# An attention and FFN layer: the shift's transpose moves to the scores' banks, and three stack loads move into the attention's program

### Which function is being tuned?

```python
Q = (x @ Wq).reshape(B, S, H, dk).transpose(0, 2, 1, 3)      # S 2048, H 16, dk 8
...
term1 = jnp.einsum('bhqd,bhkd->bhqk', Q, K)
term2 = jnp.einsum('bhqd,kd->bhqk', Q, r)
term3 = jnp.einsum('hd,bhkd->bhk', u, K)[:, :, None, :]
term4 = jnp.einsum('hd,kd->hk', v, r)[None, :, None, :]
scores = (term1 + term3 + _rel_shift(term2 + term4)) / jnp.sqrt(dk)
attn = jax.nn.softmax(scores, axis=-1)
out = jnp.einsum('bhqk,bhkd->bqhd', attn, V).reshape(B, S, H * dv)
...
x = _layernorm(x + out @ Wo + bo)
x = _layernorm(x + ffn(x))          # FP4-quantized gate, up and down
```

### What does the change do?

The transpose of the shift, its copy and its semaphores leave the slots of VectorE and go through the pieces' ring: a piece and a shift now count as uses of the same three banks, in one order, with one pair of semaphores. SyncE issues stack 0 in the first program, stacks 1 and 2 at the start of the attention's program, then the shift of unit 0, then stack 3.

```diff
-                    for u in range(STACKS):
-                        load_stack(sp, part_k, part_q, u, qst, kst, stack_in[u])
+                    load_stack(sp, part_k, part_q, 0, qst, kst, stack_in[0])
...
-    def turn_start(u):
-        return 10 * u - (u > 0)
-
     def half_use(u, i):
-        return turn_start(u) + i + (u > 0 and i >= SHIFT_AT)
-
-    def shift_use(u):
-        return turn_start(u + 1) + (SHIFT_AT if u + 1 < UNITS else 0)
+        return (EXTRA + 1) * u + i
...
+    SHIFT_AT = 3
+    before_shift = [pieces_by(u + 1, SHIFT_AT - 1) if u + 1 < UNITS else pieces_by(u, EXTRA) for u in range(UNITS)]
+
+    def shift_use(u):
+        return before_shift[u] + u
+
+    def piece_use(n):
+        return n + sum(first <= n for first in before_shift)
...
+                load_stack(sp, part_k, part_q, 1, qst, kst, stack_in[1])
+                load_stack(sp, part_k, part_q, 2, qst, kst, stack_in[2])
                 shift(0)
+                load_stack(sp, part_k, part_q, 3, qst, kst, stack_in[3])
...
                 def turn_shift(u):
-                    e = shift_use(u)
+                    m = shift_use(u)
                     pe.wait_ge(shift_done, u + 1)
-                    take_slot(e)
-                    pe.transpose(slot(e)[0:2 * TILES, 0:64].bitcast(BF16),
-                                 nhl[:, u, :, :].rearrange("p k y -> p (k y)"), eye) \
-                        .then_inc(slot_ready[e % SLOTS], 1)
+                    if m >= 3:
+                        pe.wait_ge(piece_taken, m - 2)
+                    pe.transpose(piece(m)[0:2 * TILES, 0:64].bitcast(BF16),
+                                 nhl[:, u, :, :].rearrange("p k y -> p (k y)"), eye).then_inc(piece_ready, 1)
...
-                    if n >= 3:
-                        pe.wait_ge(exp_done, n - 2)
-                    o = piece(n)
+                    m = piece_use(n)
+                    if m >= 3:
+                        pe.wait_ge(piece_taken, m - 2)
+                    o = piece(m)
...
                 def exps(n):
-                    act.wait_ge(score_ready, n + 1)
+                    m = piece_use(n)
+                    act.wait_ge(piece_ready, m + 1)
...
                 def copy_shift(u):
-                    e = shift_use(u)
-                    act.wait_ge(slot_ready[e % SLOTS], e // SLOTS + 1)
+                    m = shift_use(u)
+                    act.wait_ge(piece_ready, m + 1)
```

More of the change, by code:

```diff
@@ L403, in attention @@
     shift_kept = sem("shift_kept")
-    score_ready = sem("score_ready")
-    exp_done = sem("exp_done")
+    piece_ready = sem("piece_ready")
+    piece_taken = sem("piece_taken")
     masked = sem("masked")
@@ L423, in attention @@
     v_staged = sem("v_staged")
-    SHIFT_AT = 3
     EXTRA = 2 * TILES
-    def turn_start(u):
-        return 10 * u - (u > 0)
     def half_use(u, i):
-        return turn_start(u) + i + (u > 0 and i >= SHIFT_AT)
-    def shift_use(u):
-        return turn_start(u + 1) + (SHIFT_AT if u + 1 < UNITS else 0)
+        return (EXTRA + 1) * u + i
     FIRST_AT = 6
@@ L482, in shift @@
                     r = u % STACKS
-                    e = shift_use(u)
-                    sp.wait_ge(slot_taken[e % SLOTS], e // SLOTS + 1)
+                    sp.wait_ge(piece_taken, shift_use(u) + 1)
                     for v in range(2):
                         sp.dma_start(qst[SHIFT_ROW:SHIFT_ROW + 2, r, v, :], shT[:, u % 2, :]).then_inc(shift_in[r], 16)
+                load_stack(sp, part_k, part_q, 1, qst, kst, stack_in[1])
+                load_stack(sp, part_k, part_q, 2, qst, kst, stack_in[2])
                 shift(0)
+                load_stack(sp, part_k, part_q, 3, qst, kst, stack_in[3])
                 for u in range(UNITS):
@@ L492, in _ @@
                     if u + STACKS < UNITS:
-                        sp.wait_ge(score_ready, PIECES * (u + 1))
+                        sp.wait_ge(piece_ready, piece_use(PIECES * u + T) + 1)
                         load_stack(sp, part_k, part_q, u + STACKS, qst, kst, stack_in[u % STACKS])
@@ L581, in scores @@
                                                 skip_group_check=True)
-                    ins.then_inc(score_ready, 1)
+                    ins.then_inc(piece_ready, 1)
                 def values(n):
@@ L587, in values @@
                     g = n % ETS
-                    pe.wait_ge(exp_done, n + 1)
+                    pe.wait_ge(piece_taken, piece_use(n) + 1)
                     pe.wait_ge(masked, masked_by(n))
@@ L638, in exps @@
                 def exps(n):
-                    act.wait_ge(score_ready, n + 1)
+                    m = piece_use(n)
+                    act.wait_ge(piece_ready, m + 1)
                     if n >= ETS:
                         act.wait_ge(pv_done, n - ETS + 1)
-                    act.activation(et[:, n % ETS, :], piece(n), ACT.Exp, scale=SCALE).then_inc(exp_done, 1)
+                    act.activation(et[:, n % ETS, :], piece(m), ACT.Exp, scale=SCALE).then_inc(piece_taken, 1)
                 def copy_shift(u):
-                    e = shift_use(u)
-                    act.wait_ge(slot_ready[e % SLOTS], e // SLOTS + 1)
+                    m = shift_use(u)
+                    act.wait_ge(piece_ready, m + 1)
                     if u >= 2:
                         act.wait_ge(shift_in[(u - 2) % STACKS], 32 * ((u - 2) // STACKS + 1))
-                    act.copy(shT[:, u % 2, :], slot(e)[0:2 * TILES, 0:64].bitcast(BF16)) \
-                        .then_inc(slot_taken[e % SLOTS], 1)
+                    act.copy(shT[:, u % 2, :], piece(m)[0:2 * TILES, 0:64].bitcast(BF16)).then_inc(piece_taken, 1)
                 def take_values(k):
@@ L773, in mask @@
                     if 0 <= y <= TILES and p < T:
-                        pool.wait_ge(exp_done, n + 1)
+                        pool.wait_ge(piece_taken, piece_use(n) + 1)
                         cell = e[0:1, 128 * y - 1:128 * y] if y > 0 else spare[:]
```

### What did one profiled run look like?

How to read it: one execution, slowest core, us unless ns; L and a number is a source line. 1 busy time by engine, 2 the same in 40 slices (tenths; PEclk the granted TensorE clock), 3 DMA queues, 4 the chain that set the end, 5 groups by cost and what they waited for, 6 DMA issues and landing times. The chain is left out here.

```text
span 1055.5 us, 50106 instructions
## 1 busy us (share of the span) xinstructions
PE 860.3 (82%) x21425; PEld 604.8 (57%) x21425; DVE 813.7 (77%) x1225; ACT 740.2 (70%) x1374; POOL 288.1 (27%) x1002
## 2 busy tenths in 40 slices
PE   5726999999999999999999999999999985433352
PEld 2402666666666666666666667666666664222232
DVE  4328888888888888888888888888888853588884
ACT  4503888888888888888888888888888872323322
POOL 3224223322222322222222222223222241212121
PEclk9756999999999999999999999999999997666775
DMA  8630111221111211112211122111222100000000
GB/s 237 204 100 3 49 49 51 56 59 53 49 50 56 57 56 50 49 53 54 59 52 49 50 58 57 54 50 49 54 56 59 29 3 3 1 0 0 11 10 20
DMA packets 38969, 54.23 MB, mean 51 GB/s; under 512 B 8920, under 2 KB 30360, under 8 KB 38552
## 3 DMA queue, kind: packets, MB, share of 16 engines
q1 hardware_dynamic: 35840, 48.86, 16.8%
q10 hardware_dynamic: 2912, 2.19, 0.8%
HBM read 44.98 MB, written 5.77 MB: 48 GB/s over the span
## 5 line engine op out<-in xcount | busy, mean ns | idle before, releaser
L642 ACT ACTIVATE et<-banks 128x512 f32<-128x512 f32 x1088 | 645.5, 599 | 117.6 <-PE banks L571 71.6
L571 PE MATMUL banks<-qst,kst 98*32 98x512 bf16 (+3 forms) x4864 | 408.2, 348 | 0.0
L696 DVE CUSTOM_DVE_ANT_0 masked_scores<-banks,strip 128x1024 bf16<-128x1024 f32 x272 | 333.2, 1225 | 90.5 <-PE banks L525 74.0
L597 PE MATMUL banks<-et,vst 128*32 128x128 f32 x8704 | 340.3, 273 | 8.0 <-ACT o_raw L655 5.2
L701 DVE TENSOR_REDUCE mx<-banks 128x1 f32<-128x1024 f32 x240 | 294.0, 1225 | 52.8 <-PE banks L525 26.1
L597 PEld LDWEIGHTS banks<-et,vst 128*32 128x32 f32 x8704 | 246.6, 110 | 77.4 <-ACT et L642 15.4
L519 PE MATMUL banks<-kst,qst 96*32 96x512 bf16 (+13 forms) x2560 | 188.0, 342 | 38.6 <-PEq L226 20.1
L525 PE MATMUL banks<-kst,qst 96*32 96x512 bf16 (+11 forms) x2496 | 188.8, 349 | 20.2 <-DVE mx L696 13.7
L571 PEld LDWEIGHTS banks<-qst,kst 98*32 98x32 bf16 x4864 | 146.7, 97 | 37.7 <-ACT et L642 2.0
L519 PEld LDWEIGHTS banks<-kst,qst 96*32 96x32 bf16 x2560 | 66.2, 97 | 90.2 <-issue 42.8
L525 PEld LDWEIGHTS banks<-kst,qst 96*32 96x32 bf16 x2496 | 67.9, 97 | 68.0 <-DVE mx L696 24.0
(11 more groups left out here) (141 smaller groups left out, 737.8 us busy)
## 6 DMA issues: line engine op xcount, KB each, us to landing
kst<-parts_k SPq DMA_DIRECT2D x128, 96.0 KB
kst<-parts_k SPq DMA_DIRECT2D x128, 64.0 KB
qst<-parts_q SPq DMA_DIRECT2D x128, 48.0 KB
kst<-parts_k SPq DMA_DIRECT2D x128, 32.0 KB
qst<-parts_q SPq DMA_DIRECT2D x128, 32.0 KB
parts_q<-prt SPq DMA_DIRECT2D x21, 128.0 KB, 5.1
turn_sb<-turn SPq DMA_DIRECT2D x8, 256.0 KB, 8.4
qst<-parts_q SPq DMA_DIRECT2D x128, 16.0 KB
```

The lines of the kernel that those rows point to most:

```text
L571: ins = pe.matmul(o[32 * g:32 * g + 32, cols], kst[0:STACK_ROWS, r, v, j], qst[0:STACK_ROWS, r, v, cols], start=(cols.start == 0), stop=(c ...
L597: ins = pe.matmul(pv_bank[32 * x:32 * x + 32, out_cols], vst[:, u % 3, jb, :], et[:, g, 128 * x:128 * x + 128], start=(p == 0), stop=(p == T),
L642: act.activation(et[:, n % ETS, :], piece(n), ACT.Exp, scale=SCALE).then_inc(exp_done, 1)
L696: dve.tensor_tensor_reduce(out=masked_scores[:, e % SLOTS, :], in0=slot(e), in1=strip[:, at:at + 1024], scale=1.0, scalar=-3.0e38, op0=ALU ...
```

### How fast was the old version?

| what | value |
|---|---|
| median of 3 runs | 1055.91 us (1055.64 to 1057.45) |
| the profiled execution's own time, and its span | 1057.22 us, 1055.5 us |
| busy in the span: PE, DVE, ACT, POOL | 860.3, 813.7, 740.2, 288.1 us |
| PE busy in the 690 us from 160 to 850 | 324.50 of 340 and 333.94 of 350 us |
| DVE busy in the same two stretches | 287.56 and 296.10 us |
| ACT busy in the same two stretches | 290.99 and 299.71 us |
| granted clock there | 1.00 |

### What was expected?

SyncE's queue was taken to bound the start and TensorE to set the pace in the steady turns. 1055.9 - 16 (start) - 25 (turns) = 1015 us, put at 1014 us, between 1004 and 1025 in 8 cases of 10.

### Faster or slower?

The kernel now needs 5.0% less time.

The kernel went from 1056.01 us to 1002.84 us (medians of four runs each), 53.2 us less. The ratio is 0.9495, with a 95% interval of 0.9477 to 0.9512. The forecast had been 1014 us, between 1004 and 1025.

The account below looks back on a forecast made before the run.

Parts of the forecast that it names:

- the mechanism in the turns: After each shift TensorE waits for the slot VectorE has just finished; with the transpose moved, nearly all 0.41 us goes.
- the size of that wait: TensorE's idleness after the shift, 0.41 us in each of 62 turns, 25 us in all.
- the landing at the start: Stack 0 lands an estimated two microseconds after its last issue; TensorE starts near 56.2 us, 16 us gained.
- TensorE's clock: At the start, TensorE's shorter idleness might keep its clock up and bring a little more gain.
- 16 + 25: Gains in us: 16 from the earlier start of the attention, 25 from the wait in the 62 turns.
- one more on top: The step from the summed 1015 us to the stated 1014 us, after weighing a little more and a little less.
- The strongest way to slower: At each shift TensorE waits some 0.85 us for an exponential and the copy: turns 27 us more, 1067 us; slower 0.03.

### Why was the prediction wrong?

The forecast was 1014 us, between 1004 and 1025; the kernel took 1002.84 us.

**What made the kernel faster.** The main cause is that TensorE no longer waits, once in each turn, for VectorE to finish reading the half before. Each turn computes eight halves of 1024 score columns, each into one of two slots that VectorE reads. The transpose of the shift had taken one of these slots between the third half and the fourth, so the fourth got the slot of the half just produced, which VectorE was still reading. With the transpose moved alone and the loads left in place the kernel took 1020.3 us instead of 1056.0 us. With the transpose left in the slots and only VectorE's reading of that half cut to a quarter it took 1020.6 us instead of 1057.2 us, and the turns came out at the same 11.28 us as after the whole change. Moving only the loads took off 17.1 us and left the turns as they were. The two parts, 35.7 and 17.1 us, add up to nearly the whole 53.2 us.

**Right: the mechanism in the turns.** The prediction named this wait, once per turn, and held that the ring of three score banks, to which the transpose moved, and VectorE had room. Between 160 and 800 us, TensorE's waits for VectorE fell from 24.5 us to 2.6 us, and no wait of its matmuls for the ring of three took their place.

**Wrong: the size of that wait.** This is the step that failed. The prediction priced the wait by the idleness that TensorE's row shows, 0.42 us in the turn read and 0.41 us on average, and got 25 us for 62 turns. A turn became 0.60 us shorter, from 11.88 to 11.28 us, and the 63 turns 37.0 us: 12 us more, enough to carry the result out of the range. The idleness on the row begins where the matmuls in front are drawn as ended. Those score matmuls are drawn 0.42 us long, but where nothing holds TensorE up, the next group starts 0.22 us after they start (408.93 to 409.15 us). So 0.2 us of each wait lay under a bar that looked busy. The right reading was there before the change: from the transpose to the next half took 0.86 us, where two back-to-back groups need about 0.25 us; and the weight loads' own row showed 0.76 us of idleness at that spot, more than the 0.60 us that could be had. The Trainium skill, page Perfetto Trace Analysis, section Tensor Engine Instruction (MATMUL, LD_WEIGHTS), says that the end the profiler gives a TensorE instruction is an estimate and not an observation; the distances from start to start here agree, 0.60 us by starts where the idle row had 0.41.

**Mis-sized: the landing at the start.** The prediction put the first matmul at 56.2 us, with two microseconds for stack 0, the first unit's operands, to land after its last issue, and counted 16 us. (From the last issue's end at 53.7 us to 56.2 us are 2.5 us, so its sum holds half a microsecond more than it says.) The engines did meet at 54.3 us as forecast, but the stack had landed only by 59.0 us, 5.3 us after the last issue, so the first matmul moved by 13.2 us. This could be read before the change: the trace of the kernel before records the last completion of stack 0 5.0 us after its last issue. The next stack's loads are not needed for it: with those held back until stack 0 was in, the first matmul came at 58.6 us, 5.5 us after the last issue. Nor are ScalarE's loads of weights: in the kernel before they came 14 us after stack 0 had landed. What the 5 us consist of stays open.

**Left out: the first unit.** From the first matmul to the first transpose took 20.30 us before and 16.20 us after, 4.1 us that the sum did not hold. The prediction guessed that TensorE's clock might give a microsecond at the start; the granted clock was 0.50 in this stretch before and after. What the traces show is GpSimd: it starts at the meeting, which used to be TensorE's start too, and now runs 4.7 us ahead of TensorE. VectorE's wait for its product, 0.94 us, went away, and VectorE's add, stretched to 3.28 us beside GpSimd's add, took 0.61 us: 3.6 us of the 4.1; where the last 0.5 us went stays open. Holding GpSimd back in the changed kernel until TensorE's start brought part of it back, an add of 1.84 us and 1.23 us more to the first transpose; the kernel's time, 1003.7 us, cannot be told from that of the change.

The Trainium skill, page SBUF — State Buffer, section Who interferes with whom, says that a VectorE instruction with two inputs in SBUF contends with a GpSimd instruction that reads SBUF, and that one of them blocks until the other is through. The trace agrees: in both overlaps VectorE's add ended 0.46 to 0.47 us after GpSimd's, while its reduction with one input, beside the same add of GpSimd, took 2.29 us before and was through 2.8 us ahead of that add (86.20 and 89.04 us).

**The sum again.** By the traces 13.2 us at the start, 4.1 in the first unit, 37.0 in the turns and 1.5 at the end are 55.8 us; the forecast was 16 + 25, with one more on top. The medians give 53.2 us. The end stage took 203.2 to 204.7 us in the eight profiled kernels, these two and six variants of them, so its 1.5 us are no more than that scatter.

**The other side.** The strongest way to slower, a wait for an exponential at each shift in the ring of three, did not happen: no wait of TensorE for ScalarE at a score matmul stands among its waits after, and on the row of its weight loads such waits come to 0.8 us in three places between 160 and 800 us.

### What carries over to other kernels?

Price a wait of TensorE by starts: the distance between the starts of the groups on both sides of it, less the same distance where nothing waits. The idle time on its row leaves out what lies under the bar of the last matmuls. With a ring of two buffers, an odd use in between makes the next producer wait for the buffer just filled; move the odd use out, or have that one buffer read sooner. When the landing of a load becomes what an engine waits for, read from the trace before how long it took, even where nothing waited for it. When a start is moved, ask which engines start at the meeting and which with the data, since their distance changes what runs beside what.

### What did the runs show of the hardware that was not expected?

- Twelve loads of together 576 KB had their last completion 4.9 to 5.4 us after the last was issued, in all eight traces: the longest, 5.4 us, where the next twelve were held back, and the shorter ones also where no loads of weights ran beside them.
- VectorE's add of two 128x256 tensors took 0.61 us alone, 1.84 us and 3.28 us beside GpSimd's add, each time ending some 0.47 us after it.
- With a wait added in front of a half, TensorE started 0.15 us after VectorE's end, where it was 0.06 us with the slot's wait alone.
